# Attention stage: ScalarE's exponentials of unit n+2 put ahead of its PSUM copy of unit n

**Trace summary.** One profiled execution on the slowest core, in us unless ns is written; L12 is line 12 of the kernel. 1 busy time (PEld: TensorE's weight loads), 2 busy tenths in 40 slices (PEclk: granted clock), 3 DMA queues, 4 the chain that ended last, 5 costly groups with the idle time before them and its releaser, 6 DMA issues.

```text
span 1438.0 us, 25274 instructions
## 1 busy us (share of the span) xinstructions
PE 1355.2 (94%) x8816; PEld 952.6 (66%) x8816; DVE 839.3 (58%) x1672; ACT 597.9 (42%) x1304; POOL 388.6 (27%) x364
## 2 busy tenths in 40 slices
PE   6999989998999998889698899999999999999997
PEld 3456555665666665464588887777777777777786
DVE  3556556565656565688555426656655655664662
ACT  2356656564656573542222123334433334333331
POOL 0120202010111170006826543233332233333331
PEclk9999999999999999999799999999999999999999
DMA  8672505150514295416221459989989999999952
GB/s 328 154 215 75 115 22 115 42 119 18 118 56 100 69 180 183 160 60 226 71 48 31 143 124 340 342 252 353 355 265 331 345 286 324 343 306 299 338 121 33
DMA packets 85927, 266.26 MB, mean 185 GB/s; under 512 B 14688, under 2 KB 15072, under 8 KB 76256
## 3 DMA queue, kind: packets, MB, share of 16 engines
q1 hardware_dynamic: 38352, 172.98, 36.4%
q0 software_dynamic: 24016, 47.55, 15.7%
q10 hardware_dynamic: 23424, 43.98, 9.1%
HBM read 191.97 MB, written 41.58 MB: 162 GB/s over the span
## 4 chain that ended last, share of the span: by engine, by line
PE 85%; DVE 7%; issue 4%; ACT 2%; DMA 1%; POOL 0%; DVEq 0%; SPq 0%; ACTq 0%; POOLq 0%
PE psum L1068 21%; PE psum L1108 14%; PE psum L884 12%; PE psum L1073 8%; PE psum L911 8%; PE psum L899 6%; PE psum L924 5%; PE psum L1057 2%; PE psum L974 2%; PE psum L1087 2%; DVE arena2b L1380 1%; PE psum L988 1%; PE psum L901 1%; PE psum L831 1%; PE psum L932 1%
## 5 line engine op out<-in xcount | busy, mean ns | idle before, releaser
L1068 PE MATMUL psum<-wbuf,arena 128*128 128x352 f32 x1024 | 324.0, 459 | 0.0
L1380 DVE TENSOR_REDUCE arena2b<-psum 128x1 f32<-128x128 f32 (+7 forms) x256 | 192.0, 753 | 146.0 <-PE psum L901 143.4
L1068 PEld LDWEIGHTS psum<-wbuf,arena 128*128 128x128 f32 x1024 | 189.1, 190 | 87.3
L1169 ACT ACTIVATE arena2b<-psum,arena2b 128x128 f32<-128x128 f32 (+7 forms) x256 | 189.8, 742 | 128.6 <-DVE arena2b L1380 123.8
L1292 ACT ACTIVATE arena<-psum 128x352 f32<-128x352 f32 x96 | 44.5, 463 | 416.0 <-PE psum L1068 256.4
L1672 DVE TENSOR_TENSOR guT_lo<-psum,guT_hi 128x256 fp32r<-128x256 f32 x192 | 59.3, 350 | 260.5 <-ACT guT_hi L1284 260.1
L816 POOL DMA_INDIRECT out<-arena,slot_tok x64 | 104.8, 1637 | 328.5 <-DMA out<-arena,slot_tok 247.1
L884 PE MATMUL psum<-hT,wg 128*128 128x512 f32 x384 | 184.5, 609 | 1.9 <-ACT arena2a L304 1.9
L911 PE MATMUL psum<-ident,arena2b 128*128 128x128 f32 x1152 | 176.0, 279 | 7.0 <-DVE arena2b L330 4.7
L899 PE MATMUL psum<-ks,qs 128*128 128x512 f32 (+3 forms) x384 | 150.9, 452 | 13.6 <-issue 7.8
L330 ACT COPY arena2b<-psum 128x512 f32<-128x512 f32 (+2 forms) x192 | 101.7, 530 | 101.5 <-PE psum L911 100.7
(11 more groups left out here) (161 smaller groups left out, 2156.2 us busy)
## 6 DMA issues: line engine op xcount, KB each, us to landing
wbuf<-wgu SPq DMA_DIRECT2D x64, 1408.0 KB, 8.8
wbuf<-wd ACTq DMA_DIRECT2D x61, 512.0 KB, 5.6
qs<-arena2a SPq DMA_DIRECT2D x124, 128.0 KB, 2.4
ks<-arena2a SPq DMA_DIRECT2D x124, 128.0 KB, 2.4
wbuf<-wd ACTq DMA_DIRECT2D x61, 192.0 KB, 9.1
wm<-wmod SPq DMA_DIRECT2D x6, 1024.0 KB, 13.9
xs<-x SPq DMA_DIRECT2D x4, 1024.0 KB, 12.6
out<-boga POOLq DMA_DIRECT2D x32, 128.0 KB, 11.2
```

What stands on the lines that cost most here:

```text
L1068: last = nc.tensor.matmul(psum[:, 2 + up, 0:F], xeT[m % 2][:, k, :], gu_of(wbuf[e % WB])[:, k, cols], start=(k == 0), stop=(k == KD - 1))
L1169: nc.scalar.activation(prob[:, n % 4, 0:w], s_bank(n)[:, 0:w], ACT.Exp, bias=low[:, i % 2, h:h + 1], scale=-1.0, accum_out=den[:, i % 2, h ...
L1380: nc.vector.tensor_reduce(low[:, i % 2, h:h + 1], s_bank(n)[:, 0:(i + 1) * P], AX_X, ALU.min)\
```

**Timings so far.**

| what | value |
|---|---|
| median of 3 runs | 1443.17 us (1441.28 to 1443.3) |
| the profiled execution's own time | 1439.88 us |
| its span | 1438.0 us |
| TensorE busy in the span | 1355.2 us (94%) |
| ScalarE busy in the span | 597.9 us (42%) |
| VectorE busy in the span | 839.3 us (58%) |

**Task.**

```python
# x: 2 x 1024 x 512 float32; 16 heads of 32; 64 experts, 6 per token, hidden size 352
mod = (silu(c) @ wmod)                       # sa, ca, ga, sb, cb, gb
h = layernorm(x) * (1 + ca) + sa
qkv = einsum('bsd,ed->bse', h, w_qkv) + b_qkv
scores = einsum('bhqd,bhkd->bhqk', q, k) / sqrt(32) + causal
attn = softmax(scores, axis=-1)
out = einsum('bhqk,bhkd->bhqd', attn, v)     # then heads side by side
x = x + ga * (out @ w_out.T + b_out)
h = layernorm(x) * (1 + cb) + sb
x = x + gb * moe(h)                          # softmax gate, top 6, capacity 128, silu(g)*u, plus a shared expert
```

**Patch.** In each turn n of attention ScalarE's stream has the wait on unit n-2 and the exponentials of unit n+2 first, and its copies of unit n's transposed probabilities behind them. No instruction is added or removed, and the other engines' streams are the same.

```diff
                     for n in range(NU):
                         if last:
                             beside(n)
-                        for m in of_unit[n]:
-                            empty_unit(act, 0, it, m)
                         if n + 2 < NU:
                             if n >= 2:
                                 m = of_unit[n - 2][-1]
                                 act.wait_ge(t_ready[m % 2], use_no(it, m) + 1)
                             exps(it, n + 2)
+                        for m in of_unit[n]:
+                            empty_unit(act, 0, it, m)
                         if not last and n in ends:
                             empty_proj(act, 0, it + 1, ends[n], g2, b2)
```

**Predicted.** TensorE, busy 49.25 of 50 us in a stretch of attention, was taken as the bound. Waits of 56 us in seven steps and about 5 in the last, 61 us less a few won back, gave 1500 us (1476 to 1516).

**After the run.** The kernel now needs 3.5% more time.

The changed kernel took 1494.93 us (median of 4 runs, 1489.19 to 1496.48) against 1442.31 us for the kernel before. The ratio is 1.0349, 95% interval 1.0327 to 1.0371, that is 52.6 us more. The profiled execution of the changed kernel has a span of 1487.3 us, against 1438.0 us.

The account below looks back on a forecast made before the run.

Parts of the forecast that it names:

- The direction and the size: Whole kernel: slower, 1500 us with a range of 1476 to 1516; slower by over 0.2% had chance 0.94.
- The place: Attention units 17 to 30 have the waits; units before 16 use ScalarE's bank only every second unit and should not wait.
- The chain: At 640 keys, minima, exponentials, then the 0.58 us copy ending at about 244.12: TensorE stands about 1.1 us before its transposes.
- about every second unit: Units 17 to 30: some seven waits of about 1.1 us, say 8 us in a step, 56 us for seven steps.
- The last step: Last of the attention steps: about 5 us of added waits, since more side work lies there.
- TensorE's 8.4 us of waits for exponentials: TensorE's only waits that earlier exponentials could shorten, 6.3 + 2.1 us; a few us of them would be won back.
- The strongest way to the other side: Attention: side work and TensorE's order cover late copies, exponentials win back part of 8.4 us: about 1438 us; faster, chance 0.03.

**Why the prediction was right, and where its steps were off.**

**The direction and the size held.** 1500 us was forecast (1476 to 1516), slower with chance 0.94; 1494.93 us was measured. The main cause of the 52.6 us is the one that was named: ScalarE's bank for transposed probabilities is emptied late, and TensorE, which had no slack, stands for it. TensorE's idle time before the transposes went from 7.0 to 55.1 us, 54.6 us of it until ScalarE's copy was done. The first seven of eight attention steps became 52.7 us longer.

**The place held.** A step works through 32 units. It was said that units before 16 should not wait, since they use ScalarE's bank only every second unit. With the new order in units 0 to 15 alone the kernel took 1443.34 us (ratio 1.0, interval 0.9979 to 1.0022); in units 16 to 31 alone it took 1492.15 us, the whole loss. That it is the free unit between two uses of the bank, and not the shorter minima and exponentials of these units, was not tested.

**The chain held, and its size was a little high.** The prediction put one wait at about 1.1 us at a unit with 640 keys: VectorE's minima of the next scores, then ScalarE's exponentials, then its copy of 0.58 us, where the copy had run beside the minima. The delay there is 0.94 us: the transposes started 0.07 us behind the last scores matmul of their turn before, and 1.01 us behind it in the changed kernel. The exponentials had been counted from the start that they had in the old order, 0.10 us behind the end of the minima; with no copy ahead of them they start 0.04 us behind it. They had also been counted as 0.89 us to the end of their accumulator read, and the copy starts 0.78 us behind their start (257.13 to 257.91). Both terms in front of the copy are real. With the copy held for the minima alone, in the old order, the seven steps lost 12.5 us; the other 40.2 came only with the exponentials in front of the copy. With minima over 128 columns in both orders, the loss in seven steps falls from 52.7 to 22.0 us, and the idle time at the unit with 640 keys by the 0.53 us by which the minima there are shorter.

The Trainium skill (PSUM — Partial Sum Buffer, section "Engine vs sequencer instructions") says that ScalarE's queue is strictly first in, first out. The trace agrees: in the changed kernel, at a unit with 640 keys, the transposes start at 256.07 us, and in the old order the copy started 0.64 us behind them, so it could have started at about 256.71 us. ScalarE is idle until the exponentials start at 257.13 us, and the copy starts only behind them, at 257.91 us.

**The pattern "about every second unit" did not hold, though its sum nearly did.** The prediction had seven waits of 1.1 us in a step, each followed by a unit without one, because the next scores, issued ahead, catch up or because side work (a piece of the next step's projections) fills the time: 8 us. The trace shows nine in a step, two runs of three neighbours among them. The waits of one step, from TensorE's timeline in the changed kernel; idle time before the transposes in brackets:

```profile
258.54 0.77 PE L911 MATMUL psum<-ident,arena2b 128*128 128x128 f32 x5 [0.78 <-ACT arena2b L330]
...
262.84 0.87 PE L911 MATMUL psum<-ident,arena2b 128*128 128x128 f32 x6 [0.28 <-ACT arena2b L330]
...
268.40 0.88 PE L911 MATMUL psum<-ident,arena2b 128*128 128x128 f32 x6 [0.86 <-ACT arena2b L330]
...
275.04 0.98 PE L911 MATMUL psum<-ident,arena2b 128*128 128x128 f32 x7 [0.66 <-ACT arena2b L330]
...
277.17 0.98 PE L911 MATMUL psum<-ident,arena2b 128*128 128x128 f32 x7 [0.67 <-ACT arena2b L330]
...
279.89 0.98 PE L911 MATMUL psum<-ident,arena2b 128*128 128x128 f32 x7 [0.43 <-ACT arena2b L330]
...
286.93 1.09 PE L911 MATMUL psum<-ident,arena2b 128*128 128x128 f32 x8 [0.73 <-ACT arena2b L330]
...
289.23 1.09 PE L911 MATMUL psum<-ident,arena2b 128*128 128x128 f32 x8 [0.25 <-ACT arena2b L330]
...
292.26 1.09 PE L911 MATMUL psum<-ident,arena2b 128*128 128x128 f32 x8 [1.36 <-ACT arena2b L330]
```

That is 6.0 us of idle time as the profile draws it. The step is longer by more, 7.5 us: the end of a matmul is modelled, and one behind a stall is drawn longer (transposes of five blocks 0.77 us with a stall before them and 0.72 us without), so part of the stall is booked as busy. Between the first and the last of the seven steps' v transposes the stretch grew by 46.5 us (409.0 to 455.5), of which TensorE's busy time took 9.8 us (396.60 to 406.40) with the same matmuls in it. The Trainium skill (Perfetto Trace Analysis, section "Tensor Engine Instruction (MATMUL, LD_WEIGHTS)") says the same of the end times: they are estimated and not observed. Only the shift of a marker from step to step gives the full price. More waits, each smaller, gave almost the forecast sum: 52.7 us against 56. That the two errors cancelled is luck.

**The last step was mis-sized: 5 us forecast, 0.7 us measured.** TensorE did wait more there. In the kernel before it waited 4.7 us for VectorE's copies out of the transposes' other bank; in the changed kernel no such wait is left, and 11.6 us of waits for ScalarE's copy stand in their place. TensorE's waits to the end of the step's transposes (539.5 to 648 us), kernel before:

```profile
PE psum L911 <- DVE arena2b L330: 4.7, 5, 1.9
...
PE psum L911 <- ACT arena2b L330: 0.8, 1, 0.8
```

The changed kernel (592.2 to 701 us):

```profile
PE psum L911 <- ACT arena2b L330: 11.6, 9, 2.3
```

What the forecast had no term for is TensorE's busy time. The windows from the end of the seven steps to the first shared-expert matmul, kernel before and then the changed kernel (length, busy us of TensorE, its weight loads, VectorE, ScalarE and GpSimd, granted clock, DMA share, GB/s):

```profile
539.50:691.80 152.30, 126.01 (x964) 76.16 (x962) 113.62 (x252) 59.30 (x116) 29.82 (x29) 0.93 0.45 153
```

```profile
592.20:745.30 153.10, 122.83 (x964) 74.81 (x961) 114.13 (x252) 58.33 (x115) 29.89 (x29) 0.95 0.45 151
```

TensorE stood 4.0 us more (26.29 to 30.27), which is near the 5 us of the forecast, and with the same 964 matmuls it was busy 3.2 us less, at a mean granted clock of 0.95 against 0.93. With minima over 128 columns in both orders the clock goes the other way. The old order and then the new one:

```profile
536.10:679.60 143.50, 120.50 (x963) 73.17 (x960) 99.40 (x252) 58.54 (x116) 29.79 (x29) 0.96 0.48 163
```

```profile
558.10:707.90 149.80, 124.05 (x964) 75.35 (x962) 99.72 (x252) 58.16 (x115) 29.84 (x29) 0.94 0.45 155
```

Here the new order is 6.3 us longer: 2.75 us more of standing (23.00 to 25.75) and 3.55 us more of busy time. So the late copies cost 3 to 4 us of standing in this part in either pair, and TensorE's busy time, which went with the granted clock, hid that cost in the one and doubled it in the other. Why the clock differed, no run shows.

**Nothing was won back.** A few of TensorE's 8.4 us of waits for exponentials were to be saved, since no copy holds them up any more. The 8.4 us were read too high: they add 6.3 us of its weight loads to 2.1 us of its matmuls, and two of the three matmul waits (1.4 us) are in both. All three lie in the last step; in the seven steps before it no matmul waited for exponentials at all. Added up in the same way, the waits rose to 10.6 us. The exponentials were limited by the minima and not by the copy ahead of them: ScalarE's idle time before them went from 128.6 to 274.2 us, 258.1 us of it until the minima were done. The strongest way to the other side, side work of TensorE hiding the late copies nearly everywhere, did not come about: side work stands at some even units only, and of the nine waits above eight come behind a unit without any and one behind a unit with only four transposes of v (0.60 us, against 1.88 us for four matmuls of a projection).

**What to carry to other kernels.**

On an engine that works its queue in order, an instruction that frees a buffer for the bottleneck engine belongs ahead of one that must wait for a third engine, if its input is there first; here the swap of two instructions whose inputs are ready at different times, with no work added, cost 3.5%. Low use of an engine (ScalarE 42%) says nothing of this: what counts is when it releases what TensorE needs. Price such a wait as the full chain in front of the release, and where two profiles differ by a few us, split the stretch into the bottleneck engine's busy and idle time and look at its granted clock before giving the difference a cause.

**What the runs showed that had not been expected.**

The minima over 128 columns, meant only as a probe, made the kernel before faster: 1425.23 against 1439.82 us. In the seven steps where TensorE sets the pace (from the end of the first to the end of the seventh), VectorE's busy time fell from 247.25 to 167.41 us and the steps gained 3.4 us; in the last step, from 539.5 to 638.6 us before, VectorE's busy time fell from 69.26 to 55.08 us and 8.4 us were gained. The profile's windows, kernel before and then with the shorter minima:

```profile
539.50:638.60 99.10, 85.16 (x699) 52.65 (x697) 69.26 (x149) 45.33 (x99) 0.00 (x0) 0.95 0.43 146
```

```profile
536.10:626.80 90.70, 81.29 (x699) 51.03 (x696) 55.08 (x149) 44.52 (x100) 0.00 (x0) 0.98 0.47 156
```

The granted clock differs too, 0.95 and 0.98 as means of these windows. TensorE's busy time with the same 699 matmuls fell by 3.9 us, so only the other 4.5 us are time in which it no longer stood, and whether VectorE's relief gave all of them was not tested. Another 4.3 us of the 14.6 (1439.82 - 1425.23) lie in the stretch that the next paragraph is about, where the kernels don't differ.

Between the first shared-expert matmul and the first routed one, where these kernels don't differ, the stretch took between 153.3 and 160.9 us in the seven profiles. It took 157.6 us at a mean granted clock of 0.90 in the kernel before and 153.5 us at 0.95 in the changed one. Differences of a few us between single profiles of this kernel should be looked for there first.
